# New issue orders on all engines of a normalised cumulative-attention kernel, with TensorE fillers moved and thinned

## The diff under test

The lists of ORDER are permuted on all five queues. Every step of before is in them once again, with the exception of the fillers. `fill.K` writes K products to a spare bank (`spare_ps`), `fill.K.1` to the output unit. New are `fills.N.K` (into the bank pair of the row factors) and `fillh.N.K` (into the bank of the heads). The lists held 30+3 fillers before `wide.0.0`, then 6, 7, 4, 1 and 1; they now hold 2+2+2 before `wide.0.0` and 2 before `wide.0.1`. The option RES_ON_PE is added and empty, so that none of its code is emitted. An extract of the lists:

```diff
+RES_ON_PE = []
 "PE":
-  fill.30 mean.0 var.0 fill.3 wide.0.0 bias.0 mean.1 var.1 wide.0.1 bias.1 fill.6.1 mean.2 wide.1.0
-  var.2 fill.7.1 wide.1.1 heads.0 bias.2 wide.2.0 rowmax.0 fill.4.1 wide.2.1 mean.3 sums.0 fill.1.1
-  wide.3.0 erow.0.0 var.3 heads.1 wide.3.1 rowmax.1 bias.3 erow.0.1 mean.4 fill.1.1 var.4 sums.1
+  mean.0 fills.0.2 var.0 fill.2.1 fill.2 wide.0.0 bias.0 mean.1 var.1 fillh.0.2 wide.0.1 bias.1
+  wide.1.0 mean.2 var.2 wide.1.1 bias.2 heads.0 wide.2.0 rowmax.0 mean.3 wide.2.1 var.3 sums.0
+  wide.3.0 erow.0.0 bias.3 mean.4 wide.3.1 heads.1 var.4 rowmax.1 wide.4.0 bias.4 sums.1 erow.0.1
...
-  heads.6 urow.4.0 rowmax.6 proj.3.0 urow.4.1 sums.6 erow.5.0 erow.5.1 proj.3.1 urow.5.0 heads.7
-  urow.5.1 rowmax.7 erow.6.0 proj.4.0 erow.6.1 sums.7 proj.4.1 urow.6.0 proj.5.0 urow.6.1 erow.7.0
-  proj.5.1 erow.7.1 proj.6.0 urow.7.0 proj.6.1 urow.7.1 proj.7.0 proj.7.1
+  sums.6 urow.4.0 proj.3.0 urow.4.1 heads.7 erow.5.0 erow.5.1 proj.3.1 rowmax.7 urow.5.0 proj.4.0
+  urow.5.1 erow.6.0 erow.6.1 proj.4.1 urow.6.0 proj.5.0 urow.6.1 sums.7 erow.7.0 erow.7.1 proj.5.1
+  proj.6.0 urow.7.0 proj.6.1 urow.7.1 proj.7.0 proj.7.1
 "ACT":
-  ... lnc.7.1 res.3.1 lnd.6 expc.7.1 lng.5.0 relu.3.1 expg.5.0 lng.5.1 res.4.0 expg.5.1 cw.7.1 res.4.1
-  exph.7 relu.4.0 res.5.0 chs.7 lng.6.0 expg.6.0 lng.6.1 relu.4.1 expg.6.1 lnd.7 res.5.1 res.6.0
+  ... lng.4.1 expg.4.1 relu.3.0 res.3.1 relu.3.1 lng.5.0 res.4.0 expg.5.0 lng.5.1 expg.5.1 exph.7 cw.7.1
+  res.4.1 relu.4.0 lng.6.0 res.5.0 expg.6.0 lng.6.1 expg.6.1 chs.7 relu.4.1 lnd.7 res.5.1 res.6.0
 "DVE":
-  stats.0 stats.1 mr.0 stats.2 cum.0.0 mr.1 stats.3 cum.0.1 stats.4 ratio.0.0 ratio.0.1 stats.5 mr.2
-  cum.1.0 max.0 cum.1.1 maxh.0 stats.6 ebias.0 stats.7 cum.2.0 d.0 ratio.1 lnu.0 cum.2.1 mr.3 a.0.0
+  stats.0 stats.1 mr.0 stats.2 cum.0.0 mr.1 stats.3 cum.0.1 stats.4 ratio.0.0 cum.1.0 mr.2 ratio.0.1
+  stats.5 max.0 cum.1.1 maxh.0 stats.6 ebias.0 cum.2.0 stats.7 cum.2.1 mr.3 ratio.1 d.0 a.0.0 lnu.0
...
-  d.5 a.4.0 lnu.5 scan.4.0 a.4.1 max.6 scan.4.1 maxh.6 ebias.6 ratio.7.0 cum.7.1 d.6 a.5.0 scan.5.0
-  a.5.1 lnu.6 ratio.7.1 scan.5.1 max.7 maxh.7 a.6.0 ebias.7 scan.6.0 a.6.1 d.7 scan.6.1 final.5.0
-  lnu.7 a.7.0 scan.7.0 a.7.1 final.5.1 scan.7.1 final.6.0 final.6.1 y.7.1 final.7.0 final.7.1
+  lnu.5 cum.7.1 max.6 a.4.0 maxh.6 ebias.6 scan.4.0 a.4.1 scan.4.1 d.6 ratio.7.0 lnu.6 ratio.7.1 max.7
+  a.5.0 scan.5.0 a.5.1 maxh.7 ebias.7 scan.5.1 a.6.0 scan.6.0 a.6.1 scan.6.1 final.5.0 d.7 lnu.7 a.7.0
+  scan.7.0 a.7.1 final.5.1 scan.7.1 final.6.0 final.6.1 y.7.1 final.7.0 final.7.1
 "POOL":
-  sel.0 sel.1 biaso.0 sel.2 rstd1.0 const.0 biaso.1 scalewa.2 rstd1.1 sel.3 erest.0 biaso.2 elo.0
+  const.0 sel.0 sel.1 sel.2 rstd1.0 scalewa.2 erest.0 elo.0 scalewa.3 minus.0 sel.3 scalewa.4
...
 (SP: the sends of row factors and the stores in a new order; the stores of samples 0 and 1 later)
+            def fill_heads(n, k):
+                if n:
+                    pe.wait_ge(u_done, n)
+                    pe.wait_ge(s_chan_done, n)
+                for _ in range(k):
+                    one(head_ps[:, FILL_AT:], zeros[:, 0:C], zeros[:, FILL_AT:])
+
+            def fill_rows(n, k):
+                if n:
+                    pe.wait_ge(rg_done, 2 * n)
+                for i in range(k):
+                    one(scan_unit[:, i % 2, FILL_AT:], zeros[:, 0:C], zeros[:, FILL_AT:])
```

More of the change, by code:

```diff
@@ L48 @@
     "PE": """
-        fill.30 mean.0 var.0 fill.3 wide.0.0 bias.0 mean.1 var.1 wide.0.1 bias.1 fill.6.1 mean.2 wide.1.0
-        var.2 fill.7.1 wide.1.1 heads.0 bias.2 wide.2.0 rowmax.0 fill.4.1 wide.2.1 mean.3 sums.0 fill.1.1
-        wide.3.0 erow.0.0 var.3 heads.1 wide.3.1 rowmax.1 bias.3 erow.0.1 mean.4 fill.1.1 var.4 sums.1
-        wide.4.0 urow.0.0 heads.2 wide.4.1 rowmax.2 urow.0.1 sums.2 wide.5.0 erow.1.0 bias.4 heads.3
-        erow.1.1 prime.0 rowmax.3 wide.5.1 sums.3 urow.1.0 proj.0.0 wide.6.0 urow.1.1 heads.4 erow.2.0
@@ L54 @@
-        wide.6.1 rowmax.4 erow.2.1 proj.0.1 sums.4 urow.2.0 proj.1.0 urow.2.1 wide.7.0 heads.5 erow.3.0
-        rowmax.5 proj.1.1 erow.3.1 sums.5 wide.7.1 urow.3.0 proj.2.0 urow.3.1 erow.4.0 proj.2.1 erow.4.1
-        heads.6 urow.4.0 rowmax.6 proj.3.0 urow.4.1 sums.6 erow.5.0 erow.5.1 proj.3.1 urow.5.0 heads.7
-        urow.5.1 rowmax.7 erow.6.0 proj.4.0 erow.6.1 sums.7 proj.4.1 urow.6.0 proj.5.0 urow.6.1 erow.7.0
-        proj.5.1 erow.7.1 proj.6.0 urow.7.0 proj.6.1 urow.7.1 proj.7.0 proj.7.1
+        mean.0 fills.0.2 var.0 fill.2.1 fill.2 wide.0.0 bias.0 mean.1 var.1 fillh.0.2 wide.0.1 bias.1
@@ new lines @@
+        wide.1.0 mean.2 var.2 wide.1.1 bias.2 heads.0 wide.2.0 rowmax.0 mean.3 wide.2.1 var.3 sums.0
+        wide.3.0 erow.0.0 bias.3 mean.4 wide.3.1 heads.1 var.4 rowmax.1 wide.4.0 bias.4 sums.1 erow.0.1
+        wide.4.1 heads.2 urow.0.0 rowmax.2 prime.0 wide.5.0 sums.2 urow.0.1 erow.1.0 heads.3 rowmax.3
+        wide.5.1 erow.1.1 proj.0.0 sums.3 urow.1.0 wide.6.0 urow.1.1 heads.4 erow.2.0 rowmax.4 wide.6.1
+        erow.2.1 proj.0.1 sums.4 wide.7.0 urow.2.0 proj.1.0 urow.2.1 heads.5 erow.3.0 rowmax.5 erow.3.1
@@ L59 @@
+        proj.1.1 wide.7.1 sums.5 urow.3.0 proj.2.0 urow.3.1 heads.6 erow.4.0 rowmax.6 erow.4.1 proj.2.1
+        sums.6 urow.4.0 proj.3.0 urow.4.1 heads.7 erow.5.0 erow.5.1 proj.3.1 rowmax.7 urow.5.0 proj.4.0
+        urow.5.1 erow.6.0 erow.6.1 proj.4.1 urow.6.0 proj.5.0 urow.6.1 sums.7 erow.7.0 erow.7.1 proj.5.1
+        proj.6.0 urow.7.0 proj.6.1 urow.7.1 proj.7.0 proj.7.1
     """,
     "ACT": """
-        devsq.0 rstd.0 scalewa.0 biasw.0 sq.0.0 devsq.1 cw.0.0 rstd.1 scalewa.1 lnc.0.0 sq.0.1 biasw.1
@@ L62 @@
[L62 to L70, removed]
-        exph.7 relu.4.0 res.5.0 chs.7 lng.6.0 expg.6.0 lng.6.1 relu.4.1 expg.6.1 lnd.7 res.5.1 res.6.0
+        devsq.0 rstd.0 scalewa.0 biasw.0 sq.0.0 devsq.1 cw.0.0 rstd.1 scalewa.1 sq.0.1 cw.0.1 lnc.0.0
@@ new lines @@
+        biasw.1 expc.0.0 lnc.0.1 cw.1.0 devsq.2 sq.1.0 rstd.2 expc.0.1 cw.1.1 sq.1.1 biasw.2 cw.2.0 sq.2.0
+        devsq.3 lnc.1 exph.0 cw.2.1 sq.2.1 chs.0 expc.1 rstd.3 sq.3.0 cw.3.0 biasw.3 lnd.0 lnc.2 devsq.4
+        cw.3.1 sq.3.1 rstd.4 expc.2 exph.1 biasw.4 cw.4.0 sq.4.0 chs.1 lnc.3 lnd.1 cw.4.1 lng.0.0 expc.3
+        sq.4.1 expg.0.0 exph.2 lng.0.1 chs.2 sq.5.0 lnd.2 expg.0.1 cw.5.0 lnc.4 res.0.0 expc.4 sq.5.1 cw.5.1
+        exph.3 lng.1.0 res.0.1 chs.3 expg.1.0 lng.1.1 lnd.3 sq.6.0 expg.1.1 cw.6.0 lnc.5 expc.5 sq.6.1
@@ new lines @@
+        exph.4 cw.6.1 chs.4 lng.2.0 res.1.0 lnd.4 expg.2.0 lng.2.1 cw.7.0 relu.1.0 expg.2.1 res.1.1 lnc.6
+        sq.7.0 expc.6 relu.1.1 exph.5 lng.3.0 res.2.0 chs.5 expg.3.0 sq.7.1 lng.3.1 lnd.5 relu.2.0 expg.3.1
+        lnc.7.0 lnc.7.1 res.2.1 expc.7.0 expc.7.1 exph.6 relu.2.1 lng.4.0 chs.6 res.3.0 expg.4.0 lnd.6
+        lng.4.1 expg.4.1 relu.3.0 res.3.1 relu.3.1 lng.5.0 res.4.0 expg.5.0 lng.5.1 expg.5.1 exph.7 cw.7.1
+        res.4.1 relu.4.0 lng.6.0 res.5.0 expg.6.0 lng.6.1 expg.6.1 chs.7 relu.4.1 lnd.7 res.5.1 res.6.0
@@ L74 @@
     "DVE": """
-        stats.0 stats.1 mr.0 stats.2 cum.0.0 mr.1 stats.3 cum.0.1 stats.4 ratio.0.0 ratio.0.1 stats.5 mr.2
-        cum.1.0 max.0 cum.1.1 maxh.0 stats.6 ebias.0 stats.7 cum.2.0 d.0 ratio.1 lnu.0 cum.2.1 mr.3 a.0.0
-        max.1 scan.0.0 maxh.1 cum.3.0 ebias.1 a.0.1 cum.3.1 d.1 ratio.2 lnu.1 mr.4 scan.0.1 max.2 cum.4.0
-        maxh.2 ebias.2 cum.4.1 d.2 ratio.3 lnu.2 a.1.0 scan.1.0 max.3 a.1.1 maxh.3 ebias.3 cum.5.0 scan.1.1
-        d.3 ratio.4 lnu.3 final.0.0 cum.5.1 a.2.0 max.4 scan.2.0 maxh.4 ebias.4 a.2.1 final.0.1 scan.2.1
@@ L80 @@
-        ratio.5 d.4 lnu.4 cum.6.0 cum.6.1 max.5 a.3.0 maxh.5 ebias.5 scan.3.0 a.3.1 scan.3.1 ratio.6 cum.7.0
-        d.5 a.4.0 lnu.5 scan.4.0 a.4.1 max.6 scan.4.1 maxh.6 ebias.6 ratio.7.0 cum.7.1 d.6 a.5.0 scan.5.0
-        a.5.1 lnu.6 ratio.7.1 scan.5.1 max.7 maxh.7 a.6.0 ebias.7 scan.6.0 a.6.1 d.7 scan.6.1 final.5.0
-        lnu.7 a.7.0 scan.7.0 a.7.1 final.5.1 scan.7.1 final.6.0 final.6.1 y.7.1 final.7.0 final.7.1
+        stats.0 stats.1 mr.0 stats.2 cum.0.0 mr.1 stats.3 cum.0.1 stats.4 ratio.0.0 cum.1.0 mr.2 ratio.0.1
@@ new lines @@
+        stats.5 max.0 cum.1.1 maxh.0 stats.6 ebias.0 cum.2.0 stats.7 cum.2.1 mr.3 ratio.1 d.0 a.0.0 lnu.0
+        scan.0.0 max.1 cum.3.0 maxh.1 mr.4 ebias.1 cum.3.1 ratio.2 d.1 a.0.1 lnu.1 scan.0.1 max.2 cum.4.0
+        maxh.2 ebias.2 ratio.3 d.2 cum.4.1 lnu.2 cum.5.0 max.3 a.1.0 maxh.3 scan.1.0 ebias.3 a.1.1 final.0.0
+        scan.1.1 d.3 ratio.4 lnu.3 cum.5.1 max.4 a.2.0 maxh.4 scan.2.0 ebias.4 a.2.1 final.0.1 scan.2.1 d.4
+        cum.6.0 lnu.4 ratio.5 cum.6.1 max.5 a.3.0 maxh.5 scan.3.0 ebias.5 a.3.1 ratio.6 scan.3.1 d.5 cum.7.0
@@ L84 @@
+        lnu.5 cum.7.1 max.6 a.4.0 maxh.6 ebias.6 scan.4.0 a.4.1 scan.4.1 d.6 ratio.7.0 lnu.6 ratio.7.1 max.7
+        a.5.0 scan.5.0 a.5.1 maxh.7 ebias.7 scan.5.1 a.6.0 scan.6.0 a.6.1 scan.6.1 final.5.0 d.7 lnu.7 a.7.0
+        scan.7.0 a.7.1 final.5.1 scan.7.1 final.6.0 final.6.1 y.7.1 final.7.0 final.7.1
     """,
     "POOL": """
```

(59 more changed lines are left out.)

## The computation

```python
# G = 32 groups, 8 heads of hd = 16 channels, x is (64, 128, 64*25)
v = _gn(x)                                            # group norm, then:
w = einsum('nctv,oc->notv', v, Wa) + ba
w_sq = w * w                                          # (N, H, T*V, hd)
w_normed = w_sq / maximum(cumsum(w_sq, axis=2), 1e-12) + denom_bias
Pi = softmax(sum(w_normed, axis=-1) * temp, axis=2)   # over the 1600 positions
dots = cumsum(w_sq * Pi, axis=2) / (cumsum(Pi, axis=2) + 1e-8)
y = -(w * Pi) / (1 + dots)
out = x + relu(einsum('nctv,oc->notv', y, Wp) + bp + v)
```

## The kernel as it stood

| | before |
|---|---|
| median of 2 runs | 160.07 us (159.4 to 160.74) |
| profiled execution | 159.97 us; span of its slowest core 158.4 us |
| spans of the 8 cores | 156.1 to 158.4 us |
| mean granted TensorE clock of the cores | 0.88 to 0.921 of full speed |
| DVE busy | 124.4 us (79% of the span) |
| PE busy | 119.3 us (75%) |
| ACT busy | 111.9 us (71%) |
| POOL busy | 67.2 us (42%) |

### Its profile

One profiled execution on the slowest core, in us unless ns is written; L12 is line 12 of the kernel. 1 busy time (PEld: TensorE's weight loads), 2 busy tenths in 40 slices (PEclk: granted clock), 3 DMA queues, 4 the chain that ended last, 5 costly groups with the idle time before them and its releaser, 6 DMA issues.

```text
span 158.4 us, 3272 instructions; the slowest of 8 cores (156.1 to 158.4 us)
## 1 busy us (share of the span) xinstructions
PE 119.3 (75%) x953; PEld 75.5 (48%) x953; DVE 124.4 (79%) x153; ACT 111.9 (71%) x163; POOL 67.2 (42%) x92
## 2 busy tenths in 40 slices
PE   5985919986877899858896979655959769686770
PEld 2444416353555676535463546334644535354530
DVE  0339579799999986899999899989779479359642
ACT  3014825659869869898999999999786857764740
POOL 0000460300330300375872673797463999564400
PEclk9999975899999659999999599999585795999999
DMA  3999997000000002122231640371220724003755
GB/s 99 250 291 287 336 333 280 21 0 0 0 4 0 15 20 61 32 66 50 55 78 46 231 91 7 84 246 30 67 78 7 252 70 192 15 2 131 282 212 207
DMA packets 9537, 17.93 MB, mean 113 GB/s; under 512 B 5456, under 2 KB 6992, under 8 KB 9520
## 3 DMA queue, kind: packets, MB, share of 16 engines
q1 hardware_dynamic: 9520, 17.72, 35.2%
HBM read 9.33 MB, written 8.40 MB: 112 GB/s over the span
## 4 chain that ended last, share of the span: by engine, by line
PE 23%; ACT 21%; DVE 20%; issue 20%; DMA 9%; SPq 3%; ACTq 1%; DVEq 1%
DMA x<-in_x 9%; PE w_unit L411 6%; DVE cum L748 5%; ACT scan_unit L599 5%; DVE g L798 4%; ACT r L606 4%; PE scan_unit L450 4%; PE scan_unit L460 4%; ACT cum L569 3%; PE w_unit L505 3%; DVE g L807 3%; DVE bn L729 2%; ACT cum L565 2%; PE out_unit L366 2%; PE head_ps L366 2%
## 5 line engine op out<-in xcount | busy, mean ns | idle before, releaser
L707 POOL TENSOR_TENSOR w<-w,r 128x800 f32<-128x800 f32 x15 | 31.2, 2086 | 9.4 <-ACT r L606 9.3
L411 PE MATMUL w_unit<-x,wa_scaled 128*128 128x512 f32 (+1 forms) x64 | 28.0, 564 | 3.7 <-ACT g L554 2.1
L729 DVE BATCH_NORM_STATS2 bn<-x 128x6 f32<-128x400 f32 x32 | 16.1, 564 | 10.3 <-DMA x<-in_x 10.3
L505 PE MATMUL out_unit<-w,wp_neg 128*128 128x512 f32 (+1 forms) x48 | 22.5, 599 | 1.0 <-ACT out_unit L625 1.0
L599 ACT ACTIVATE scan_unit<-g,s_chan 128x800 f32<-128x800 f32 x16 | 14.9, 931 | 7.7 <-DVE g L798 6.6
L411 PEld LDWEIGHTS w_unit<-x,wa_scaled 128*128 128x128 f32 x64 | 12.0, 208 | 14.8 <-issue 14.6
L560 ACT ACTIVATE w<-w_unit,bias_w 128x800 f32<-128x800 f32 x16 | 14.8, 923 | 4.7 <-PE w_unit L411 4.7
L798 DVE SCALAR_TENSOR_TENSOR g<-g,scan_unit 128x800 f32<-128x800 f32 x16 | 15.6, 975 | 2.9 <-PE scan_unit L450 2.0
L606 ACT ACTIVATE r<-scan_unit 128x800 f32<-128x800 f32 x16 | 13.4, 836 | 5.5 <-PE scan_unit L450 2.9
L748 DVE TENSOR_TENSOR_SCAN cum<-g,cum,spare_ps 128x800 f32<-128x800 f32 x8 | 15.0, 1877 | 0.7 <-ACT g L554 0.5
L755 DVE SCALAR_TENSOR_TENSOR cum<-cum,g 128x1600 f32<-128x1600 f32 (+2 forms) x10 | 14.8, 1478 | 0.9 <-ACT cum L569 0.9
(11 more groups left out here) (70 smaller groups left out, 199.9 us busy)
## 6 DMA issues: line engine op xcount, KB each, us to landing
x<-in_x SPq DMA_DIRECT2D x7, 800.0 KB, 16.4
out<-w SPq DMA_DIRECT2D x7, 800.0 KB, 4.2
bounce<-parts_e SPq DMA_DIRECT2D x18, 50.0 KB
bounce<-parts_u SPq DMA_DIRECT2D x18, 50.0 KB
stack_e<-bounce SPq DMA_DIRECT2D x6, 150.0 KB, 2.8
stack_u<-bounce SPq DMA_DIRECT2D x6, 150.0 KB, 2.5
x<-in_x SPq DMA_DIRECT2D x2, 400.0 KB, 4.8
out<-w SPq DMA_DIRECT2D x2, 400.0 KB, 2.4
```

Source lines behind the costliest of these rows:

```text
L411: last = nc.tensor.matmul(w_unit[:, lo:hi], wa_scaled[n][:, :], xt[n][:, h * HALF + lo:h * HALF + hi], start=True, stop=True)
L505: last = nc.tensor.matmul(z_unit(n, h)[:, lo:hi], wp_neg[:, :], wt[n][:, h * HALF + lo:h * HALF + hi], start=False, stop=True, skip_group_ ...
L707: pool.tensor_tensor(half(wt[n], h), half(wt[n], h), half(rt[n], h), ALU.mult).then_inc(y_pool, 1)
L729: last = dve.bn_stats(bn[:, n, q, :], xt[n][:, q * QUARTER:(q + 1) * QUARTER])
```

## A guess before measuring

No engine alone was taken to bound the kernel: first the load of x, then nearly full VectorE and ScalarE, finally the row-factor loop. Terms 1 + 2.5 - 1 = 2.5 us less gave 157.6 us, range 154.3 to 161.0.

## Timing with the edit

The edit cost 3.7% of the run time.

The changed kernel takes 165.48 us (median of 12 executions, 164.78 to 167.32), the kernel before 159.72 us (10 executions, 158.54 to 161.18). The ratio is 1.037, with a 95% interval of 1.032 to 1.041: slower, and above the range that was predicted.

The account below looks back on a forecast made before the run.

Parts of the forecast that it names:

- Seven fillers on the chain and a product issued earlier: Near the start: dropping fillers (2.14 us) and issuing the second sample's first product earlier gains no more than 1 us.
- The middle is a reshuffle of full engines, counted as zero.: Between 70 and 90 us: VectorE and ScalarE are nearly full, so reordering there changes the time by zero.
- Near the end 2.5 us leave sample 6's loop: Sample 6's loop: moving out the last softmax's bias (1.49 us) and its sums (1.03 us) saves 2.5 us.
- 0.5 for the collision with an output product: Sample 6's loop: 0.5 us of the saving is taken back because the output product still collides with the loop.
- 0.5 us given back at sample 7's first addend: Near the end: the last logarithm of the sums waits behind a relu ahead of that addend, costing 0.5 us.
- The fewer fillers: At the start: 28 fewer early fillers may slow first products by about 1.4 us each, hidden under x's load, costing nothing.
- The strongest way to the other side: Saturated middle: thinned fillers leave TensorE at slow clock, products take 3 us, giving 163.5 us; slower by over 2%: 0.12.

## Afterwards

### Why the prediction was wrong

The prediction was 157.6 us, 154.3 to 161.0; the kernel takes 165.48 us, 3.7% more than before. The main cause is the new order itself, and not the fillers: with the old fillers back under the new lists the kernel took 166.18 us (3.8% slower than before, as with the new ones). Most of it is shown for the second part of the lists: with the new order only after 98 us, and the old fillers, it took 164.41 us (2.5%). With the new lists and the thinned fillers only up to 98 us it took 164.19 us (2.3%), of which the fillers may hold up to 1.3%; what the early order costs by itself, about 1%, is a difference of runs whose intervals overlap. In both stretches the traces show one pattern: steps for later samples, 1.8 to 2.1 us long on VectorE, and products and sums on TensorE, are queued ahead of steps that the chain through the one unit of row factors waits for. That this pattern carries the loss is read from traces; putting back single steps did not bring the time back, and no kernel had the list of one engine alone changed, so which step or engine costs how much is not shown.

Point by point:

- *Seven fillers on the chain and a product issued earlier: 1 us gained near the start.* The gain came, smaller than one trace says, and was lost. The product ended 2.03 us earlier and sample 0's first addend 1.27 us earlier (medians of eight cores); in five other kernels with the same lists up to there the addend was 0.09 to 0.64 us earlier. But the second addend came 4.14 us later, a swing of 5.4 us in one step, since on TensorE its spread of row factors now stands behind a large product and the sums of sample 1 (it ended at 54.05 us instead of 49.83), and on VectorE the addend stands behind three steps of samples 1 to 3. The failed step is the one that stopped there: I compared the lists around the first products and took what followed as given.
- *"The middle is a reshuffle of full engines, counted as zero."* This is the step that failed most: it put at nothing a reordering that, with the old fillers, made the kernel 3.8% slower. With the new lists after 98 us alone the lag grew from 0.05 to 2.9 us between 98 and 115 us, and by another 1.6 us around the row factors of sample 7 (medians of eight cores). That VectorE was busy for 19.75 of 20 us says how much work is done, not which work. The new list does the running sum of sample 2 (1.88 us) ahead of the last short step of sample 0's softmax, sample 3's running sum and sample 2's ratio (cum.3.1, ratio.2) ahead of sample 0's second addend, and sample 6's ratio and sample 7's running sum (ratio.6, cum.7.1) ahead of sample 3's second scan and sample 4's first addend. In the last place, with the new lists after 98 us alone, the time from addend to addend went from 7.48 to 9.14 us on the slowest cores. Work done early is worth nothing when the chain is what ends last: on the slowest cores sample 7's last running sum came 8 us earlier, and the span was 5.1 us longer. With the new lists and fillers kept to the first 44 us alone the kernel took 164.41 us, and sample 0's second addend came 2.8 us later, where the thinned fillers alone had it 0.4 us earlier: so damage is done by the order ahead of that loop too, and shows where the next short step is waited for. The Trainium skill says in "PSUM — Partial Sum Buffer", section "Engine vs sequencer instructions", that the queues of ScalarE, VectorE and GpSimd are strictly first in, first out. The trace agrees: in that kernel TensorE idled 2.81 us for a VectorE step of 0.32 us that stood behind two of 1.88 and 1.81 us.
- *Near the end 2.5 us leave sample 6's loop, less 0.5 for the collision with an output product.* From sample 6's first to its second addend the time fell from 3.65 to 2.93 us, so moving the softmax's bias out gained 0.7 us, where its 1.49 us were counted in full. From its first `expg` to its second it rose from 2.79 to 3.85 us, by the collision with the next output product: on the three cores where that took 1.55 to 1.71 us the way was 2.78 to 2.96 us, on the five where it took 3.00 us, at the slower clock, 3.75 to 3.95. So the 0.5 us for the collision was 1.1. From its first addend to its second `expg` the net is a loss of 0.3 us: the term of 2.5 us was mis-sized. It was read off the chain of one core, the slowest, where the softmax's sums of 1.03 us stood in the way; on the median core the way from sample 6's second addend to its first `expg` was 3.15 us before the change and 3.15 us after it.
- *0.5 us given back at sample 7's first addend.* It was 0.45 us. What I did not see comes behind it: two output products back to back ahead of the last row factors, and 5.24 us from addend to `expg` instead of 3.63. With one of the two moved back the stretch took 3.56 us, but the kernel 165.59 us, no less; its profiled execution was 0.9 us later ahead of that stretch already, with the same lists up to there.
- *The fewer fillers (27 fewer ahead of the first product, not 28) fall under the load of x and cost nothing.* Wrong in the old order: with the fillers alone thinned the kernel before took 162.13 us (1.3% slower, 0.6 to 2.0). In the new order their return bought nothing. It may be that they help only a schedule that is tight and not one in which the chain waits for other steps anyway; that is a guess from these two runs.
- *The strongest way to the other side: TensorE left at the slower clock through the middle, 0.3 us for each of a dozen halves, 163.5 us.* (With 160.07 us before, these terms give 163.7.) The side was right and the reason is not the main one. In the middle, between 70 and 90 us, the granted clock was 0.88 against 0.93 before. Between 36 and 60 us it was 0.72 in the changed kernel (before: 0.86) and 0.93 with the old fillers back, on the slowest cores, at the same time of the whole.

### What to carry to other kernels

When fixed lists are permuted, do not judge a stretch by busy shares. Walk the chain that ends last and ask at each step, on every engine that it needs, which long steps now stand ahead of it; each can add up to its length, less what slack there was (2.09 us ahead of one scan cost 0.8). Where two engines hold a step to the same moment, moving it on one gains nothing: sample 0's second spread put ahead on TensorE, with its addend left behind long steps on VectorE, and sample 1's steps put ahead on both, made the kernel 6.6% slower than before instead of 3.7%. Cutting two schedules at the same moment on every queue, and joining new to old and old to new, is a quick way to find in which stretch a reordering loses; what else differs, here the fillers, has to be kept the same on both sides of the comparison.

### What the hardware showed that I had not expected

The large products took 1.57 or 3.00 us for the same work, as the granted clock stood at 2.4 or 1.2 GHz, and which one a product met differed from core to core of one execution. With identical lists up to there, sample 0's first addend came up to 1.2 us apart from kernel to kernel (medians of eight cores).

In three of the experimental kernels' profiled executions the clock records also hold a grant of 0.81, between the two levels. With the middle of the lists old again and the rest new it stood in turn with the slower level on six of the eight cores from about 100 us on. The busy times of its slowest core (us, length, busy of each engine, granted clock, DMA):

```profile
100.00:150.00 50.00, 39.40 (x281) 25.66 (x282) 34.97 (x35) 34.39 (x48) 33.45 (x30) 0.63 0.25 79
```

and of the same core near its end:

```profile
152.00:162.00 10.00, 8.66 (x63) 5.02 (x61) 5.58 (x6) 5.44 (x6) 1.88 (x1) 0.81 0.47 188
```

The Trainium skill tells of such a level in "TensorE: Matmul & The Clock Gate", section "Seeing it yourself": a current limit that takes a whole die to 13/16 of 2.4 GHz once three of its cores run dense products. The number agrees. That a whole die has it does not: on one die two of the four cores showed it and the other two did not. It came here while TensorE was busy for 39.40 of 50 us, so it is worth a look at the clock before two orders are compared. None of the conclusions above rests on the kernel that shows it most; in the other two (new lists after 98 us alone, and old fillers under the new lists) two cores show it, from 152 us on only, behind the steps that the conclusions rest on.
